# Summing a picked key's steps on TensorE while turning it, and two buffers for the distances

## The diff under test

- TensorE sums the 16 products: `turn_over` accumulates 16 multiplications of `prod` by 64 times the identity and 16 of `cmp` by the identity into one turned code, the pick's expert number. The halvings are gone, and the experts keep their natural order.
- The pick's column is found by a bit mask on its position; each row of candidates has a width that is a power of two (64 places instead of 54, the unused ones set to -3e38).
- VectorE splits the weights into three bf16 parts from SBUF before they are turned; before, it did this with the turned weights. ScalarE copies all three in one operation.
- VectorE decodes the turned code into a row number and a distance (`code_dve`); before, ScalarE copied both from the turned packs.
- `offs` has two buffers, for which the similarities have one instead of two. The quotas of `advance` differ.

```diff
--- before.py
+++ after.py
@@ -38,12 +39,14 @@
 PART = PE_N // SPLIT
 
 
-BLOCKS = [(0, 1, 16), (1, 1, 8), (2, 2, 5), (4, 4, 3), (8, 8, 1)]
+
+BLOCKS = [(0, 1, 16, 16), (1, 1, 8, 8), (2, 2, 5, 8), (4, 4, 3, 4), (8, 8, 1, 1)]
 FIRST = [0] * 17
-for _a0, _na, _nb in BLOCKS:
+for _a0, _na, _nb, _w in BLOCKS:
     for _a in range(_a0, _a0 + _na):
-        FIRST[_a + 1] = FIRST[_a] + _nb
+        FIRST[_a + 1] = FIRST[_a] + _w
 NCAND = FIRST[16]
+HALF_AT, FOURTH_AT, ONE_AT = FIRST[1], FIRST[4], FIRST[8]
 
 
 class Own:
@@ -194,7 +197,7 @@
     m.up = carve(NC, D)
     m.wkey = carve(KD, 2 * PH * PKEYS)
     m.xnT = carve(KD, TOK)
-    m.offs = carve(P * SUB // 2).bitcast(BF16).rearrange("p (t a) -> p t a", t=SUB)
+    m.offs = [a.bitcast(BF16).rearrange("p (t a) -> p t a", t=SUB) for a in (carve(P * SUB // 2), m.tokens4[:, :])]
     m.iota_hi = m.iotag[:, :, :].rearrange("p j e -> p (j e)")[:, 0:NC * SET // 2].bitcast(BF16)
     m.iota_lo = m.iotap[:, 0:P // 2].bitcast(BF16)
...
@@ -204,33 +207,31 @@
         m.lo.append(attf[:, o:o + 1024].bitcast(BF16).rearrange("p (t a) -> p t a", t=SUB))
         m.hi.append(attf[:, o + 1024:o + 1280].bitcast(BF16).rearrange("p (g n) -> p g n", g=SUB // SET))
         m.hw.append(attf[:, o + 1280:o + 2048].bitcast(BF16).rearrange("p (m n) -> p m n", m=3))
-    m.sims, m.rest = [m.ht[0][:, :], m.tokens4[:, :]], m.ht[1][:, :]
+    m.sims, m.rest = m.ht[0][:, :], m.ht[1][:, :]
     s0, s1 = m.hs[0][:, :], m.hs[1][:, :]
     m.top = s0[:, 0:256]
     m.topi = s0[:, 256:512].bitcast(U32)
     m.w16 = s0[:, 512:640]
     m.j16 = s0[:, 640:768].bitcast(U32)
-    m.packs = s1[:, 0:384]
+    m.w_picked, m.wres = s1[:, 0:P], s1[:, P:3 * P].rearrange("p (a n) -> p a n", a=2)
     m.di = s1[:, 384:512].bitcast(BF16).rearrange("p (s m h) -> p s m h", s=2, m=16)
     m.key_f = s1[:, 512:768]
-    m.i1h = s1[:, 768:832].bitcast(BF16)
-    m.i2h = s1[:, 832:896].bitcast(BF16)
-    m.q_h = s1[:, 896:960].bitcast(BF16)
-    m.cand = m.ybias_f[:, 0:432].rearrange("p (h j) -> p h j", h=PH)
-    m.cand2 = m.ybias_f[:, 432:864].rearrange("p (h j) -> p h j", h=PH)
-    lk = m.ybias_f[:, 864:2048].bitcast(BF16)
-    edges = [m.thr[:, :, :].rearrange("p e m -> p (e m)").bitcast(BF16), m.xg[1][:, P * 3 // 2:D].bitcast(BF16)]
-    m.ta, m.tm, m.td = (a.rearrange("p (m h) -> p m h", h=PH) for a in (edges[0][:, 0:P], edges[0][:, P:2 * P], edges[1]))
+    m.jh, m.wide, m.bh = (s1[:, 768 + n * P // 2:768 + (n + 1) * P // 2].bitcast(BF16) for n in range(3))
+    m.ju = s1[:, 960:1024].bitcast(U16)
+    m.mask = s0[:, 768:832].bitcast(U16)
+    m.w3 = s0[:, 832:1024].bitcast(BF16).rearrange("p (a n) -> p a n", a=3)
+    m.cand = m.ybias_f[:, 0:512].rearrange("p (h j) -> p h j", h=PH)
+    m.cand2 = m.ybias_f[:, 512:1024].rearrange("p (h j) -> p h j", h=PH)
+    m.prod = m.ybias_f[:, 1024:2048].bitcast(BF16).rearrange("p (m n) -> p m n", m=16)
+    edges = m.thr[:, :, :].rearrange("p e m -> p (e m)").bitcast(BF16)
+    m.ta, m.tm = (a.rearrange("p (m h) -> p m h", h=PH) for a in (edges[:, 0:P], edges[:, P:2 * P]))
     m.cmp = carve(16 * P // 2).bitcast(BF16).rearrange("p (m n) -> p m n", m=16)
-    m.prod = lk[:, 0:2048].rearrange("p (m n) -> p m n", m=16)
-    m.prod2 = m.rest.bitcast(BF16).rearrange("p (m n) -> p m n", m=16)
-    m.jh = lk[:, 2048:2176]
-    m.bh = lk[:, 2176:2304]
+    m.ident_b = m.iotag[:, :, :].rearrange("p j e -> p (j e)")[:, P // 2:P].bitcast(BF16)
+    m.ident_k = m.iotap[:, P // 2:P].bitcast(BF16)
+    m.chunk = m.lower[:, :]
     m.hi_place = [m.xg[0][:, n * P // 2:(n + 1) * P // 2].bitcast(BF16) for n in range(2)]
     m.lo_off = [m.xg[0][:, P:2 * P], m.iotag[:, :, :].rearrange("p j e -> p (j e)")[:, P:2 * P]]
     m.wpart = [m.xg[1 + n][:, 0:P * 3 // 2].bitcast(BF16).rearrange("p (k m t) -> p k m t", m=3, t=SUB) for n in range(2)]
-    m.wres = s0[:, 768:1024].rearrange("p (a n) -> p a n", a=2)
-    m.sum8 = m.ybias_f[:, 0:512].bitcast(BF16).rearrange("p (m n) -> p m n", m=8)
     return m
 
 
@@ -1261,8 +1262,8 @@
 
 SIMILAR_AT = (2, 3)
 TURN_AT = 5
-NEXT_QUOTA = (24, 24, 6, 6, 200)
-LATER_QUOTA = (0, 0, 0, 0, 0, 24, 24, 24)
+NEXT_QUOTA = (20, 20, 20, 3, 200)
+LATER_QUOTA = (0, 0, 0, 0, 0, 20, 20, 20)
 WEIGHTS_AT = (3, 5, 7, 8, 9, 10, 11, 12)
 
@@ -1280,9 +1281,9 @@
             q.then_inc(s["wkey_done"], 1)
     e.wait_ge(s["ys1_ready"], GT)
     for i in range(NT):
-        if i == 4:
-            for half in range(4):
-                similar_pe(e, m, s, half // 2, half % 2)
+        if i == 4 or i == 12:
+            for half in range(2):
+                similar_pe(e, m, s, i // 12, half)
         e.wait_ge(s["scaled_n"], i + 1)
         if i > 1:
             e.wait_ge(s["xn_ready"], i - 1)
@@ -1317,8 +1318,11 @@
         if i % 4 == 0 and i:
             group(i // 4 - 1)
             if i == 4:
-                for half in range(4):
-                    similar_act(e, m, s, half // 2, half % 2)
+                for half in range(2):
+                    similar_act(e, m, s, 0, half)
+        if i == 13:
+            for half in range(2):
+                similar_act(e, m, s, 1, half)
     group(NT // 4 - 1)
 
 
@@ -1331,7 +1335,9 @@
         for k in range(16):
             e.memset(m.ta[:, k, :], float(FIRST[k]))
             e.memset(m.tm[:, k, :], float(k))
-            e.memset(m.td[:, k, :], float(FIRST[k] - FIRST[k - 1]) if k else 0.0).then_inc(*own.up())
+        e.memset(m.cand, -3e38)
+        e.tensor_copy(m.ident_b, m.ident[:, :])
+        e.tensor_scalar(m.ident_k, m.ident[:, :], float(PKEYS), None, ALU.mult).then_inc(*own.up())
         e.wait_ge(own.sem, own.n)
 
     def group(q):
@@ -1392,9 +1398,9 @@
 
 def similar_act(e, m, s, i, half):
     e.wait_ge(s["sims_done"], 2 * i + half + 1)
-    if i > 1:
-        e.wait_ge(s["sims_taken"], i - 1)
-    e.copy(m.sims[i % 2][:, half * 512:(half + 1) * 512], m.banks[:, B_SIM, :]).then_inc(s["sims_copied"], 1)
+    if i > 0:
+        e.wait_ge(s["sims_taken"], i)
+    e.copy(m.sims[:, half * 512:(half + 1) * 512], m.banks[:, B_SIM, :]).then_inc(s["sims_copied"], 1)
 
 
 
@@ -1433,12 +1439,12 @@
 
     e.wait_ge(s["sims_copied"], 2 * i + 2)
     picked = yield from top16(lambda g: m.top[:, g * 16:(g + 1) * 16], lambda g: m.topi[:, g * 16:(g + 1) * 16],
-                              m.sims[i % 2].rearrange("p (g k) -> p g k", k=PKEYS), m.rest.rearrange("p (g k) -> p g k", k=PKEYS))
+                              m.sims.rearrange("p (g k) -> p g k", k=PKEYS), m.rest.rearrange("p (g k) -> p g k", k=PKEYS))
     e.wait_ge(own.sem, picked)
     tp = m.top.rearrange("p (h s r) -> p h s r", h=PH, s=2)
-    for a0, na, nb in BLOCKS:
+    for a0, na, nb, w in BLOCKS:
         sh = [P, PH, na, nb]
-        q = e.tensor_tensor(m.cand[:, :, FIRST[a0]:FIRST[a0 + na]].rearrange("p h (a b) -> p h a b", a=na),
+        q = e.tensor_tensor(m.cand[:, :, FIRST[a0]:FIRST[a0 + na]].rearrange("p h (a b) -> p h a b", a=na)[:, :, :, 0:nb],
                             bcast(tp[:, :, 0, a0:a0 + na], "p h (a o) -> p h a o", sh, o=1),
                             bcast(tp[:, :, 1, 0:nb], "p h (o b) -> p h o b", sh, o=1), ALU.add)
     q.then_inc(*own.up())
@@ -1458,83 +1464,60 @@
     turned = lambda a: a.rearrange("p (h r) -> p r h", h=PH)
     e.tensor_copy(m.jh.rearrange("p (r h) -> p r h", h=PH), turned(m.j16)).then_inc(*own.up())
     placed = own.n
-    if i > 0:
-        e.wait_ge(s["packs_turned"], i)
-    e.tensor_scalar(m.packs[:, 0:P].rearrange("p (r h) -> p r h", h=PH), turned(m.w16), 0.0, None, ALU.max)
+    e.tensor_scalar(m.w_picked.rearrange("p (r h) -> p r h", h=PH), turned(m.w16), 0.0, None, ALU.max).then_inc(*own.up())
+    weighed = own.n
     by_rank = lambda a: a.rearrange("p m (r h) -> p m r h", h=PH)
     every_rank = lambda a: bcast(a, "p m (o h) -> p m o h", [P, 16, 16, PH], o=1)
 
     def compare(position, edge):
         e.tensor_tensor(by_rank(m.cmp), bcast(position, "p (o r h) -> p o r h", [P, 16, 16, PH], o=1, h=PH),
                         every_rank(edge), ALU.is_ge).then_inc(*own.up())
-
-    def products(dst, steps):
-        e.tensor_tensor(by_rank(dst), by_rank(m.cmp), every_rank(steps), ALU.mult).then_inc(*own.up())
         return own.n
 
-    def halve(src, dst, w, ready):
-        e.wait_ge(own.sem, ready)
-        if w > 1:
-            e.tensor_tensor(dst[:, 0:w, :], src[:, 0:2 * w:2, :], src[:, 1:2 * w:2, :], ALU.add).then_inc(*own.up())
-        else:
-            e.tensor_tensor(dst, src[:, 0, :], src[:, 1, :], ALU.add).then_inc(*own.up())
+    def after(n, q, *operands):
+        e.wait_ge(own.sem, n)
+        q(*operands).then_inc(*own.up())
         return own.n
 
     yield
-    e.wait_ge(own.sem, placed)
-    compare(m.jh, m.ta)
+
+    if i > 0:
+        e.wait_ge(s["packs_turned"], i)
+    part = after(weighed, e.tensor_copy, m.w3[:, 0, :], m.w_picked)
+    compared = compare(m.jh, m.ta)
     yield
-    e.wait_ge(own.sem, own.n)
-    b, k = products(m.prod, m.td), products(m.prod2, m.di[:, 0, :, :])
```

(147 more changed lines are left out.)

## The computation

```python
q = (x_norm @ wq).reshape(B, T, HEADS, 2, DIM_KEY)          # 8 heads, DIM_KEY 128
sim = jnp.einsum('bthpd,hkpd->pbthk', q, keys)              # 64 keys for each of 2 halves
s1, i1 = jax.lax.top_k(sim[0], 16)
s2, i2 = jax.lax.top_k(sim[1], 16)
all_idx = (i1[..., :, None] * 64 + i2[..., None, :]).reshape(B, T, 8, 256)
all_scores = (s1[..., :, None] + s2[..., None, :]).reshape(B, T, 8, 256)
final_scores, pk = jax.lax.top_k(all_scores, 16)
final_idx = jnp.take_along_axis(all_idx, pk, axis=-1)        # 128 of 4096 experts per token
wd, wu = expert_down[final_idx], expert_up[final_idx]
hidden = gelu(jnp.einsum('btd,bthkd->bthk', x_norm, wd)) * relu(final_scores)
out = jnp.einsum('bthk,bthkd->btd', hidden, wu)
```

## The kernel as it stood

| what | before |
| --- | --- |
| time, median of 3 runs | 1912.75 us (1912.65 to 1914.81) |
| the profiled execution: its own time / span | 1910.9 us / 1909.6 us |
| busy in the span: TensorE, VectorE, ScalarE | 1590.6, 1216.0, 1007.8 us |
| the chain that ended last: share of VectorE, TensorE, ScalarE | 43%, 35%, 7% |
| last part of a selection (L1518), first and 16th start | 1002.1 and 1839.9 us, so 55.9 us per tile |
| granted TensorE clock, mean of the span | 0.897 of full |

### Profiler output for the unedited kernel

One profiled execution on the slowest core, in us unless ns is written; L12 is line 12 of the kernel. 1 busy time (PEld: TensorE's weight loads), 2 busy tenths in 40 slices (PEclk: granted clock), 3 DMA queues, 4 the chain that ended last, 5 costly groups with the idle time before them and its releaser, 6 DMA issues.

```text
span 1909.6 us, 43193 instructions
## 1 busy us (share of the span) xinstructions
PE 1590.6 (83%) x15248; PEld 1391.3 (73%) x15248; DVE 1216.0 (64%) x5267; ACT 1007.8 (53%) x3498; POOL 139.9 (7%) x167
## 2 busy tenths in 40 slices
PE   7876879999963999998645788888988888888887
PEld 3443569999963999998445677777877777777776
DVE  5995531111125233332397999999999999999973
ACT  4885123333222111111238678777777777787874
POOL 0000011111042111110420000000000000000000
PEclk9997579999965999999868798999898999999899
DMA  7000255555555577776340000000000000000000
GB/s 217 12 2 12 95 190 190 175 195 182 186 157 191 187 248 256 248 256 240 110 163 2 2 5 2 4 5 4 5 5 5 2 4 5 5 5 5 5 4 7
DMA packets 91019, 171.45 MB, mean 90 GB/s; under 512 B 7989, under 2 KB 43701, under 8 KB 90422
## 3 DMA queue, kind: packets, MB, share of 16 engines
q1 hardware_dynamic: 83990, 150.07, 23.4%
q0 software_dynamic: 6816, 18.62, 3.2%
HBM read 152.15 MB, written 16.52 MB: 88 GB/s over the span
## 4 chain that ended last, share of the span: by engine, by line
DVE 43%; PE 35%; ACT 7%; issue 2%; DMA 2%; POOL 1%; DVEq 0%; ACTq 0%; POOLq 0%
PE banks L1141 11%; PE banks L889 7%; PE banks L873 7%; ACT weights L1642 7%; DVE att L1691 5%; DVE att L1689 4%; DVE hs L1427 4%; DVE hs L1414 4%; PE banks L1166 4%; DVE weights L1700 3%; DVE ht L1417 2%; DVE hs L1422 2%; DVE hs L1409 2%; DVE ybias L1472 2%; DVE att L1684 2%
## 5 line engine op out<-in xcount | busy, mean ns | idle before, releaser
L1642 ACT ACTIVATE weights<-iotap,xg 128x128 bf16<-128x128 bf16 x1024 | 306.1, 387 | 92.3 <-DVE att L1689 92.0
L1642 ACT ACTIVATE weights<-iotap,iotag 128x128 bf16<-128x128 bf16 x1024 | 306.1, 387 | 88.0 <-DVE att L1689 87.7
L1560 PE MATMUL banks<-weights 128*128 128x256 f32 x1024 | 290.4, 434 | 49.0 <-DVE weights L1700 49.0
L1560 PEld LDWEIGHTS banks<-weights 128*128 128x128 f32 x1024 | 211.0, 216 | 80.4 <-DVE weights L1700 50.7
L1595 PEld LDWEIGHTS banks<-att 128*128 128x128 bf16 x6144 | 210.2, 102 | 81.2 <-DVE att L1691 66.0
L1575 PEld LDWEIGHTS banks<-weights 128*128 128x128 f32 x2048 | 262.1, 201 | 8.8 <-issue 1.2
L1595 PE MATMUL banks<-att 128*128 128x32 bf16 x6144 | 217.3, 197 | 55.3 <-DVE att L1691 55.3
L1575 PE MATMUL banks<-weights 128*128 128x128 f32 x2048 | 261.9, 284 | 0.8 <-ACT weights L1308 0.8
L1227 ACT ACTIVATE ht<-banks,bcol 128x128 f32<-128x128 f32 x156 | 44.5, 368 | 270.6 <-PE banks L1141 264.1
L941 ACT ACTIVATE ht<-banks,bcol 128x128 f32<-128x128 f32 x312 | 88.8, 368 | 185.8 <-PE banks L889 185.8
L889 PEld LDWEIGHTS banks<-tokens,weights 128*128 128x128 f32 x1248 | 147.4, 194 | 3.7 <-DVE tokens L908 1.0
(11 more groups left out here) (246 smaller groups left out, 2286.1 us busy)
## 6 DMA issues: line engine op xcount, KB each, us to landing
weights<-in_w1T SPq DMA_DIRECT2D x39, 1024.0 KB, 4.9
weights<-in_W SPq DMA_DIRECT2D x39, 1024.0 KB, 6.6
weights<-in_W SPq DMA_DIRECT2D x47, 512.0 KB, 3.9
rows_out<-ys SPq DMA_DIRECT2D x78, 128.0 KB, 1.7
weights<-in_w2T SPq DMA_DIRECT2D x8, 1024.0 KB, 11.1
weights<-in_downT SPq DMA_DIRECT2D x4, 1024.0 KB, 5.5
weights<-in_up SPq DMA_DIRECT2D x4, 1024.0 KB, 9.1
weights<-in_xT SPq DMA_DIRECT2D x4, 512.0 KB, 4.2
```

What stands on the lines that cost most here:

```text
L1560: x = e.matmul(banks[:, B_OUT + i % 2, 0:D], m.hid[:, c, i % 2 * P:(i % 2 + 1) * P], m.up[:, c, :], start=(c == 0), stop=(c == NC - 1))
L1642: x = e.activation(m.offs[:, t, :], m.iota_lo, ACT.Identity, bias=m.lo_off[i % 2][:, k * SUB + t:k * SUB + t + 1])
```

## A guess before measuring

VectorE was taken as the tightest engine; 24 us over 15 tiles, about 8 us in the last tile and about 2 us before the first make 34 us off 1912.8, or 1879 us, range 1860 to 1898.

## Timing with the edit

Run time went down by 1.2%.

| what | after |
| --- | --- |
| time, median of 4 runs | 1889.34 us (1887.96 to 1893.47), against 1913.78 us of the kernel before beside it |
| ratio | 0.9875, 95% interval 0.9856 to 0.9894: 1.25% faster |
| span of the profiled execution | 1886.8 us (before 1909.6) |
| busy in the span: TensorE, VectorE, ScalarE | 1608.7, 1152.3, 999.6 us |
| granted TensorE clock, mean of the span | 0.902 of full |

The spans divide as follows. The marks are the starts of the first `spread` operation on VectorE (L1684 before, L1671 after) in each tile.

The account below looks back on a forecast made before the run.

Parts of the forecast that it names:

- VectorE is the limit: Last stage, sixteen rounds of one 128-token tile: VectorE the tightest engine, 97.05 of 100 us busy in a steady stretch.
- 4.3 us less work per tile: VectorE per tile: a pass, halving chains and small pack operations go, new operations and wider rows come; sum 4.3 us less.
- The term for what comes: VectorE per tile: some eleven operations on 128 columns at 0.2 to 0.3 us each, four from before; net about +1.5 us.
- A new stall of about 4.5 us per tile: VectorE after decoding waits while ScalarE places first distances: 4.8 us, about 0.4 us covered by other work; about 4.5 us stall.
- About 2 us of old waits ended by the second distance buffer: VectorE's old waits for ScalarE, 49.1 us over 93 steps, end with two distance buffers: about 2 us per tile.
- Steady tiles 54.3 us: VectorE time per tile goes from 55.9 to about 54.3 us; 1.6 us over 15 tiles is 24 us.
- The last tile, 8 us: Last tile, no selection left, paced by placing and reading one buffer in turn; two buffers give back about 8 us.
- The start, 2 us saved: Before the first tile, a shorter chain gives about 2 us.
- The way to the other side: TensorE waits for stalled spread and weights, stall atop its longer work: about 1 us per tile slower, 1925 us; slower: 0.07.
- TensorE's 2 us more per tile: TensorE gains 35 bf16 multiplications, put at about 2 us, less three fp32 turns of 0.2 to 0.3 us each.

## Afterwards

### Why the prediction came out right, and which of its terms were wrong

**The main cause.** The change took 4.0 us of work per tile off VectorE (53.2 to 49.2) and brought a new wait of 4.5 us, for distances that ScalarE can place only after VectorE's decoding. The two cancel. The 1.9 us by which a steady tile fell (55.9 to 54.0 us) come from an old wait of 2.3 us per tile that ended. To end it, the change's quotas, by which the selection's steps are dealt out between the spreads, are enough: with nothing but these quotas the kernel before went from 1914.24 to 1879.2 us, and a tile from 55.9 to 53.5 us. That is more than the whole change brought (1889.34 us; the ratios' intervals, 0.9806 to 0.9839 and 0.9856 to 0.9894, do not meet).

At these quotas everything else of the change cost 10 us: a tile went from 53.5 back to 54.0 us, and the first tile took 64.1 us against 57.0. The cost at the start can be avoided: the change with 60 instead of 24 steps of the second selection ahead of the first tile took 1877.24 us, within the intervals the same as the quotas alone. What the rest of the change brings at the old quotas was not run. There its second distance buffer may have ended the same wait, so the runs show that the quotas suffice, and not that the buffer could not have done it.

| per steady tile, us | VectorE busy | VectorE waits | tile |
| --- | --- | --- | --- |
| kernel before | 53.2 | 2.3, for a distance buffer | 55.9 |
| kernel before, quotas alone | 53.2 | none | 53.5 |
| the change | 49.2 | 4.5, for the first distances after decoding | 54.0 |
| the change, decoding one step earlier | 49.2 | 1.1 for distances, 0.3 to 2.1 for turned weights | 52.1 |
| the change, with the halvings as extra work | 54.1 | 4.5, and 0.3 for TensorE | 59.7 |
| the change, the turning on TensorE doubled | 49.3 | 4.5, and 0.3 to 3.2 for TensorE | 55.3 |

**VectorE is the limit: right in the main.** The prediction read it from 97% of busy time. With the quotas alone VectorE works 53.2 of 53.5 us, and the profile shows no wait of it in the steady tiles. Adding the halvings as extra work lengthened the tile by 5.7 us for 4.9 us of busy time (one run). TensorE's work as a whole was not the limit, but its turning comes onto the path when it is late: doubling it (one run), 1.8 us at the full clock, lengthened eight of thirteen tiles by 0.1 to 0.5 us and the other five by 2.0 to 3.2 us.

**4.3 us less work per tile: nearly right, by luck.** Measured 4.0 us. The prediction's own terms do not add up to its 4.3 us: one pass of 1.2 us, halvings of 4.8 and small operations of 1.0 go, 1.5 and 0.2 us come, which is 5.3 us less. Carried on over 15 tiles, this would have made its forecast about 1864 us, as an estimate. The term for what comes was too small: the kernel after has fourteen small operations for splitting and decoding, 3.4 us, in place of four that took 1.0 us, so 2.4 us more and not 1.5. The slip of 1.0 us stood against this error and hid it. The halvings (4.8 us) and the packing operations (1.0 us) measured as priced.

**A new stall of about 4.5 us per tile: right.** The prediction saw that ScalarE can place a tile's first distances only once VectorE has decoded the code, and that VectorE's next operation reads them; it priced this at 16 activations of 0.30 us less 0.4 us. The wait measured 4.5 us. Decoding one step earlier cut it to 1.1 us, and the kernel took 1862.84 us. With this order VectorE came early for the turned weights and waited 0.3 to 2.1 us for them, 1.5 in the mean.

**About 2 us of old waits ended by the second distance buffer: right in size, not shown in cause.** This step is the one that carried the gain, and its reason failed. The wait of 2.3 us stood at one spread that came 3.2 us after the one before it, while placing takes 4.8 us. The change's quotas put the spreads at least 5.5 us apart, and the wait went without a second buffer: it is absent with the quotas alone, and with the change reduced to one buffer the 13 steady tiles took 701.7 us against 701.4. The prediction had no term for the quotas. Its size came out right because the quotas ended just this wait. As far as the cause goes that is luck, unless the buffer alone would have done it at the old quotas, which was not run. Its rows gave the wait's total, 49.1 us over 93 steps, and it placed it "mostly near the end and at the joints": about half stood in the last tile, the rest at one step of each tile.

**Steady tiles 54.3 us: right.** They took 54.0. Fifteen tiles at 1.6 us less made 24 us in the prediction; the 13 steady ones brought 25.2 us.

**The last tile, 8 us: too large.** The steps there fell from 5.6 to 4.7 us, as two buffers should bring about, but only four of them did; the first step grew from 4.6 to 7.0 us. The last tile gave 3.2 us and the one before lost 1.3. With one buffer the last tile took 65.6 us instead of 59.7, so here the buffer does work.

**The start, 2 us saved: a loss instead.** The first spread came at 1008.0 us in both kernels (1008.0 to 1012.2 in all runs), so nothing was saved ahead of it, and the first tile took 4.3 us more. The change makes only 24 steps of the second tile's selection ahead of the first decoding, where the kernel before makes 54, though VectorE stood still for 9.4 us there, waiting for the first turned weights; and with one buffer of similarities ScalarE stood still for 6.6 us. With 60 steps the first tile took 51.6 us; how the 12.5 us divide between the two was not separated. The two misses at the ends, 6.1 and 6.3 us, make 12.4 us; the steady tiles gave 1.2 us back. That is about the 10 us by which the forecast of 1879 us fell short.

**The way to the other side** was that the stall would come on top of TensorE's own longer work. TensorE's 2 us more per tile did not matter, since it still waited 2.7 us per tile for the last weights of a tile and 1.4 us for the products.

**The clock of TensorE** was no term of the prediction, and the changed kernel's steady tiles show no trace of it: they took 54.0 us each. Where VectorE stands waiting for the turned weights, the clock during the turning sets the length of the tile. With the decoding one step earlier the turning took 2.1 to 3.9 us after a wait of about 3.7 us, and the tiles took 51.0 us where it took 2.1 and 52.8 where it took 3.9. With the turning doubled, 16 multiplications of 128 columns took 1.68 us, 0.105 us each, in a long tile, at a granted clock of 0.50, and 0.91 us, 0.057 us each, in a short one at 1.00: TensorE's 1.2 and 2.4 GHz levels. The Trainium skill, "TensorE: Matmul & The Clock Gate", section "Wait — 56ns, not 53.3ns?", gives 106.7 ns from start to start for 128 columns cold and 55.6 ns warm; the trace agrees.

### What to carry to other kernels

For an engine that takes its work in order, busy time and waits always add up to the period. Where one engine has hardly any wait, find the single step at which it stands before anything is rewritten: here a reordering of unchanged work brought 2.4 us per tile, and 4.0 us less of work, with the new wait that came with it, nothing beyond that. When an operation is moved from one engine to another, look at who must start after it: a decoding of 0.8 us moved to VectorE directly ahead of what depends on it, by way of 4.8 us on ScalarE, cost 4.5 us of waiting, and the same decoding one step earlier about 2.6 us. Only then did the saved work pay: 52.1 us per tile, against 53.5 with the quotas alone. Change quotas in a run of their own, or their gain will be credited to the rest.

### What the runs showed that was not expected

- Wait without cost: with the quotas alone TensorE stood still for 6.9 us of every tile in one place, before the turning. The kernel before had about as much in three places (28.0, 17.1 and 16.1 us over some nine tiles, 6.8 us per tile), and its tile was 2.4 us longer. How long TensorE waits in all says nothing here about the tile.
- TensorE's slower clock can come back as a wait of another engine: with the turning doubled, three of thirteen tiles took 57.2 instead of 54.4 us, and in all three the doubled turning took 6.7 to 6.8 us instead of 3.9. After a wait of 2.2 us in the same place (L1543) the next eight multiplications took 3.8 us in some tiles of that run and 2.0 us in others, and after a wait of 3.65 us the single turning, with the decoding one step earlier, took anything from 2.1 to 3.9 us. So the length of the wait alone does not tell which of the two follows.
